# GpSimd writes the duplicated 64 columns of the layer norm, VectorE the 192 columns

### What is the reference?

```python
def _layernorm(x, axis=-1, eps=1e-05):
    m = jnp.mean(x, axis=axis, keepdims=True)
    v = jnp.var(x, axis=axis, keepdims=True)
    return (x - m) / jnp.sqrt(v + eps)

h = tokens(x)                                   # 64 x 197 x 192
h = h + attention_1_head(_layernorm(h))         # norm 1
h = h + routed_ffn(_layernorm(h))               # norm 2
h = h + attention_12_heads(_layernorm(h))       # norm 3
h = h + patch_and_class_ffn(_layernorm(h))      # norm 4
```

### What was edited?

VectorE writes the 192 columns of each tile alone. GpSimd writes the other 64 columns from the same source, with the same mean and reciprocal root, in its own `norm` stage, and raises a new semaphore `xn_tail`. The transposes wait for both.

```diff
+        xn_tail = both("xn_tail")
...
+                if name[:4] == "norm":
+
+                    n = int(name[4])
+                    pool.wait_ge(rstd_ready[p], norm_count(n, it))
+                    if not (n == 1 and isinstance(it, int) and it == 0):
+                        pool.wait_ge(xn_turned[p], norm_count(n, it) - 1)
+                    pool.nop(nofuse=True)
+                    for t in range(T):
+                        last = g.tensor_scalar(xn[p][:, t, D:DD], norm_source(p, n)[:, t, 128:D],
+                                               moments[p][:, t, 0:1], rstd[p][:, t:t + 1], ALU.subtract, ALU.mult)
+                    last.then_inc(xn_tail[p], 1)
...
             def turn_tokens(p, it, n, b):
                 pe.wait_ge(xn_ready[p], norm_count(n, it))
+                pe.wait_ge(xn_tail[p], norm_count(n, it))
...
                 for t in range(T):
-                    for at, lo in ((0, 0), (D, 128)):
-                        last = v.tensor_scalar(xn[p][:, t, at:at + D - lo], norm_source(p, n)[:, t, lo:D],
-                                               moments[p][:, t, 0:1], rstd[p][:, t:t + 1], ALU.subtract, ALU.mult)
+                    last = v.tensor_scalar(xn[p][:, t, 0:D], norm_source(p, n)[:, t, :],
+                                           moments[p][:, t, 0:1], rstd[p][:, t:t + 1], ALU.subtract, ALU.mult)
                 last.then_inc(xn_ready[p], 1)
```

### What does the profiler show before the change?

The page is one execution under the profiler, slowest core; times in us unless marked ns, Lnnn a source line. Parts: engine busy times, 40 slices in busy tenths (PEclk is TensorE's granted clock), DMA queues, the critical chain, the costliest instruction groups (busy, mean ns, idle before and its releaser), DMA issues.

```text
span 3144.3 us, 63620 instructions
## 1 busy us (share of the span) xinstructions
PE 2774.9 (88%) x23190; PEld 2559.1 (81%) x23190; DVE 2032.8 (65%) x5096; ACT 1497.6 (48%) x2964; POOL 358.3 (11%) x746
## 2 busy tenths in 40 slices
PE   6689888998999899889989998998899899989868
PEld 4588888888888888888888888888888888888756
DVE  4476667667666766766676667667766766676534
ACT  2245545554554455455445554554555455445421
POOL 0111111001111110111111011111101111110000
PEclk9799999999999999999999999999999999999979
DMA  4321222122222222222222222122212222221221
GB/s 117 103 87 55 88 72 86 54 88 86 67 75 76 83 62 80 86 81 61 88 71 71 71 88 86 56 86 71 88 54 88 86 65 77 74 85 48 66 77 34
DMA packets 101365, 238.74 MB, mean 76 GB/s; under 512 B 24950, under 2 KB 78471, under 8 KB 90316
## 3 DMA queue, kind: packets, MB, share of 16 engines
q1 hardware_dynamic: 101324, 238.18, 24.8%
HBM read 164.70 MB, written 13.82 MB: 57 GB/s over the span
## 4 chain that ended last, share of the span: by engine, by line
PE 69%; DVE 19%; issue 4%; ACT 3%; POOL 3%; SPq 1%; DMA 1%; DVEq 0%; POOLq 0%; ACTq 0%
PE banks L646 36%; PE banks L691 16%; PE banks L828 4%; DVE hx L970 4%; PE banks L797 3%; DVE stats L956 3%; PE banks L815 3%; DVE nmax L1063 3%; PE banks L671 3%; POOL rstd L592 2%; ACT tokT L1211 2%; DVE inv L1074 2%; PE banks L708 1%; DVE hx L1047 1%; DVE moments L961 1%
## 5 line engine op out<-in xcount | busy, mean ns | idle before, releaser
L1063 DVE TENSOR_REDUCE nmax<-banks 99x4 f32<-99x788 f32 x384 | 360.6, 975 | 85.5 <-PE banks L797 83.1
L590 POOL TENSOR_TENSOR var_eps<-moments,eps 99x2 f32<-99x2 f32 x256 | 49.9, 195 | 2646.2 <-DVE moments L961 2646.2
L1246 ACT ACTIVATE probs_rest<-banks 99x396 f32<-99x396 f32 x512 | 246.6, 502 | 108.7 <-PE banks L815 102.9
L646 PE MATMUL banks<-tokT,fc_wT 128*128 128x198 f32 x1920 | 289.4, 304 | 5.8 <-DVE tokT L995 1.2
L815 PE MATMUL banks<-q_stack,shared 128*99 128x198 f32 x1536 | 271.3, 278 | 16.6 <-ACT probs_rest L1246 13.0
L646 PEld LDWEIGHTS banks<-tokT,fc_wT 128*128 128x128 f32 x1920 | 266.6, 218 | 15.8 <-DVE tokT L995 15.0
L646 PE MATMUL banks<-tok_wT,xT 128*99 128x192 f32 x1536 | 276.1, 330 | 0.9 <-ACT xT L1202 0.9
L1074 DVE RECIPROCAL inv<-sums 128x198 f32<-128x198 f32 x192 | 267.2, 1392 | 6.6
L691 PE MATMUL banks<-fc_wT,hidT 128*99 128x192 f32 x1536 | 268.0, 326 | 0.0
L691 PE MATMUL banks<-w_sb,hidT 128*99 128x192 f32 x1536 | 266.2, 326 | 0.0
L646 PEld LDWEIGHTS banks<-tok_wT,xT 128*99 128x99 f32 x1536 | 243.7, 168 | 11.3 <-issue 9.4
(11 more groups left out here) (187 smaller groups left out, 5197.3 us busy)
## 6 DMA issues: line engine op xcount, KB each, us to landing
shared<-w_split SPq DMA_DIRECT2D x64, 1152.0 KB
xin<-in_x_dram SPq DMA_DIRECT2D x32, 1176.0 KB
w_sb<-in_L_ffn_W_dram SPq DMA_DIRECT2D x64, 576.0 KB, 5.6
q_stack<-hi SPq DMA_DIRECT2D x128, 148.5 KB, 2.5
shared<-hi SPq DMA_DIRECT2D x128, 148.5 KB, 2.6
q_stack<-low SPq DMA_DIRECT2D x64, 148.5 KB, 2.5
shared<-low SPq DMA_DIRECT2D x64, 148.5 KB, 2.5
out_dram<-hx SPq DMA_DIRECT2D x64, 73.5 KB
```

The costliest lines, as they stand in the source:

```text
L646: last = t_.matmul(dst, a, b, start=(j == 0), stop=(j == len(pairs) - 1))
L1063: v.tensor_reduce(nmax1[p][:, :, 2 * j:2 * j + 2].rearrange("p t h -> p h t"), src, AX, ALU.max, negate=True).then_inc(nmax1_ready[p], 1)
L1246: s_.activation(ring(p, s).rearrange("p k s -> p (k s)"), b[s % 2][0:R, 0:T * SP_], ACT.Exp).then_inc(p1_ready[p], 1)
```

### How fast was the old version?

| | |
|---|---|
| time, median of 3 | 3152.64 us |
| profiled execution: time, span | 3146.11 us, 3144.3 us |
| granted TensorE clock, mean | 0.966 |
| TensorE matmul busy | 2774.9 us (88%) |
| VectorE busy | 2032.8 us (65%), 5096 instructions |
| ScalarE busy | 1497.6 us (48%) |
| GpSimd busy | 358.3 us (11%), 746 instructions |
| chain that ended last: TensorE, VectorE, GpSimd | 69%, 19%, 3% |
| of it VectorE's writes of the norm (L970) | 4% |

### Faster or slower?

The kernel now needs 0.88% more time.

The changed kernel takes 3179.24 us (3175.66 to 3183.06, four runs) against 3151.83 us for the kernel before beside it: a ratio of 1.0088, 95% interval 1.0070 to 1.0105. It is slower by some 27 us, where 40 us less was forecast.

The account below looks back on a forecast made before the run. TensorE was taken as busiest, but held by a chain of waits through the normalisation three times a turn. Of 52 to 65 us given back, two thirds were counted, about 40 us: 3112 us, range 3085 to 3148 us.

Parts of the forecast that it names:

- VectorE's writes stand on the chain: Normalisation, three places a turn, 32 turns: two writes off VectorE give back 0.54 to 0.68 us each, 52 to 65 us.
- GpSimd's write costs an estimate of 0.25 us: GpSimd's write of 64 columns: at the low end between 187 ns and 610 ns, 0.5 us for both.
- GpSimd starts with no hop from another engine: Start of GpSimd's writes at a norm: no hop from another engine needed; no size of its own given.
- At norm 3 of one slot a regrouping copy delays GpSimd's writes: Norm 3 of one slot: a 0.6 us regrouping copy stands ahead of GpSimd's writes and eats into the gain.
- The engines disturb each other: Writes beside other engines' work: 0.1 to 0.2 us per norm left for it, from 1.30 and 1.58 against 1.08 us.
- The slower end, 3170 us: Norm's tail: GpSimd's write takes 0.61 us and slows VectorE, TensorE waits some 0.2 us longer at three places; slower: chance 0.09.

### Why was the prediction wrong?

The forecast was 40 us less; the change cost 27 us. The main cause is that the norm now ends with GpSimd's second write, and that TensorE's transposes, which wait for it, start later: at two of the three places of a turn where the chain of waits runs through the norm it ends 0.26 and 0.45 us later than the last of VectorE's four writes did, counted from the start of the reciprocal root, and at the third at about the same time (2.36 against 2.40 us). With GpSimd's two writes kept, but into a buffer that nobody waits for, and VectorE writing everything, the kernel took 3110.12 us instead of 3179.24 us; with GpSimd writing one tile's columns instead of two, VectorE the other's, and everything else of the change kept, it took 3086.00 us.

- *VectorE's writes stand on the chain, and two of them gone give back 52 to 65 us, 0.54 to 0.68 us at each of three places in a turn.* The chain was right; that the total came close was luck. With nobody writing the 64 columns the kernel took 3080.86 us against 3152.29 us, 71 us less. But VectorE's last write ended only 0.44 us sooner at each place, and the shortest turn of the loop, at full clock, fell by 1.35 us (89.66 to 88.31), some 43 us in 32 turns. About all of the rest is the lower clock, which the sum did not have: it added 0.41 us a turn instead of 1.38.
- *GpSimd's write costs an estimate of 0.25 us, 0.5 us for both, about as much as VectorE's remaining two.* This is the step that failed. The estimate was taken from a tensor-scalar of one column (187 ns) with constant operands. The write with two per-row operands took 0.63 to 0.66 us in the mean; the pair took 1.15 us alone and 1.39 us beside VectorE, whose two took 0.67 us. With 8 columns a write still took 0.44 to 0.47 us, so some two thirds of it do not go by the width.
- *GpSimd starts with no hop from another engine.* True, but it gained nothing by it: it started 0.25 us after its own reciprocal root, VectorE 0.12 us after it; and TensorE began 0.14 us after GpSimd's end, where it had begun 0.04 us after VectorE's. At norm 4 of slot 1 the transposes start 2.50 us after the start of the root instead of 2.15 us; of these 0.35 us the later start and the longer way to TensorE are 0.23, the length of the writes (1.39 us against 1.30 us) most of the rest.
- *At norm 3 of one slot a regrouping copy delays GpSimd's writes.* It does: the transposes start at 2.71 us instead of 2.15 us there, the largest delay of the three; TensorE had idled 0 us at that place and now idles 0.50 us. But with the writes put ahead of the copies the kernel took 3186.78 us, no less than 3179.24 us: that place fell to 2.42 us, still above 2.15, and the lower clock took back more than the turn had gained.
- *What VectorE's lighter load is worth elsewhere* was not a term of the sum. Over the three places the transposes start 0.96 us later, and yet the turn at full clock grew by 0.58 us only. Where nobody writes the columns, the places gain 0.97 us and the turn 1.35; where GpSimd writes 8 of them, 0.14 and 0.53. Where VectorE makes all four writes the turn gains no more than the places: 0.60 for 0.61 us with the copies held back, 0.34 for 0.46 with GpSimd writing a spare buffer. So some 0.4 us a turn seem to come from VectorE being free sooner; at which wait is not shown.
- *The engines disturb each other, 0.1 to 0.2 us per norm.* Half right. Beside VectorE, GpSimd's own pair was stretched from 1.15 to 1.39 us, but VectorE's writes hardly were (0.67 us beside GpSimd's, 0.64 us without). What the forecast had read from the rows was the work of GpSimd's copies: in the kernel before they stretched VectorE's four writes from 1.12 us to 1.30 and 1.58 us. With the kernel before changed only so that the copies wait for these writes, it took 3107.01 us. The change puts the copies behind GpSimd's writes as well, so it gains from this too, and would by this reading have lost more than 27 us without it. At norm 4 of slot 0 the transposes start at 2.45 us with the copies beside VectorE's four writes, at 1.99 us with the copies held back, and at 2.50 us after the change.
- *The slower end, 3170 us: a GpSimd write as long as the 0.61 us of a copy ends after the four writes would have.* This was the path that the kernel took, with 3179.24 us measured. Two details of it missed: VectorE was hardly slowed, and the 0.2 us later at each of three places were 0.35, 0.56 and 0.05 us. That the copy's time fitted is luck: the copy is of 512 columns, and most of the write's time does not go by the width. The chance of 0.09 was far too low: of the two GpSimd times that it set side by side, 187 and 610 ns, the forecast took the low one for the operation that resembled it in name.
- *Not in the sum at all: the clock.* A turn of the kernel before took 89.75 us at a granted clock of 1.00, 90.80 us at 0.98 and 92.55 us at 0.96. The clock fell to 0.50 (1.2 GHz) behind TensorE's waits at norm 4. In the changed kernel this adds 1.54 us a turn instead of 1.38; with GpSimd writing one tile it adds nearly nothing (mean turn 88.75, shortest 88.71 us). How many of 28 turns inside the loop lose the clock goes with TensorE's idle time ahead of these transposes, but only roughly: 0 to 7 turns in the four kernels where it idled 1.5 to 1.8 us a turn there (nobody writing the columns, GpSimd writing a spare buffer or one tile of two, the copies held back), 19 to 26 turns in the other four, where it idled 2.1 to 2.8 us. Within each group the count does not follow the idle time, and what makes one turn lose the clock and the next keep it, with the same waits, is not settled: with GpSimd writing 8 columns the shortest turn was 0.53 us below that of the kernel before, the lower clock added 1.97 us a turn, and the time was 3154.11 us, no gain.

### What carries over to other kernels?

Before work is given to an engine that is idle, price one instruction there with the very operands it will have, and add its start and the way to the reader: here two GpSimd writes of 64 columns cost 1.39 us, where four VectorE writes cost 1.12 us alone and 1.30 us beside a copy. Split the work so that both engines end together: one write on GpSimd beside three on VectorE ended within 0.1 us and made the kernel 2% faster, where two beside two made it 0.9% slower. And look at what else the engine runs beside a critical write: holding back copies that were not urgent was worth 44 us by itself (3107.01 against 3150.72 us), two thirds of the 65 us that the split of one beside three, which moves the copies too, brought in all.

### What did the runs show of the hardware that was not expected?

GpSimd's tensor-scalar with two per-row operands has a cost of some 0.45 us in this kernel that does not go by the width, worked out from 0.47 us for 8 columns and 0.66 us for 64, while a copy of 512 columns takes 0.61 us.

GpSimd's copies slow VectorE's tensor-scalars in SBUF, two copies by 0.46 us over four writes (1.58 against 1.12 us); its tensor-scalars hardly do (0.67 against 0.64 us for two), but are slowed themselves (1.15 to 1.39 us for two). In the changed kernel a VectorE write of 192 columns took 0.37 us in the median, alone as well as when it began while GpSimd's write ran, but 0.66 us when it began while a copy ran. In the kernel before, each of the 92 writes of 192 columns that began while a copy ran ended 0.12 us after that copy (at norm 4 of slot 1 the copy ended at 1503.38, the write at 1503.50). The Trainium skill's "GPSIMD Engine Reference", section "Key points", says that GpSimd shares its SBUF interfaces with VectorE and contends with some forms of VectorE's instructions; the traces agree that there is contention, and show which side paid for it here.

Small changes of TensorE's waits moved the lower clock's share of a turn by about as much as its length at full clock, and either way. With the 64 columns dropped the turn at full clock fell by 1.35 us and the mean turn, which holds the lower clock, by 2.32 us. With GpSimd writing 8 columns the turn at full clock fell by 0.53 us, and the mean turn rose by 0.06 us.
